# Moving the first gate, the splits of x and the last step's weight work in a gated delta-rule layer with feed-forward

## What was changed

- Gate of step 0: its projection (`project_gate`) goes from step 0 into the first build, in two other PSUM banks; its tanh on ScalarE stands at the end of the first build, its product on VectorE (`open_gate`) ahead of the Gram product in step 0. Within every gate, the matmuls with wg_hi now come before those with wg_lo. The row sums of the decays (crow) use a half of another bank.
- Splits of x for chunks 1 to 3: xb_hi is written by ScalarE (`high_x`) and xb_lo by GpSimd (`low_x`), both by VectorE before. The first wg_lo on GpSimd stands behind the spread of the first build.
- Last step: VectorE's `join_w(1)` stands ahead of the layer norm scale and of the split of the first feed-forward weights.
- Feed-forward: the last step's scaling, turning and output projection, and the parts behind them, stand two blocks later (of the last step's, all but its squares and its rms; x1 of chunks 2 and 3 one or two blocks later).

```diff
+            def project_gate(step, b):
+                c, bank = chunk(step), gate_bank(step, b)
+                wg_hi_done.wait(pe, group(step), 1)
+                parts = [(x[:, c, k, b, HALO:], wg_hi[:, k]) for x in (xb_hi, xb_lo) for k in range(KT)]
+                for n, (x, w) in enumerate(parts):
+                    mm(bank[:], lhsT=x, rhs=w, start=n == 0, stop=False)
+                wg_lo_done.wait(pe, group(step), 1)
+                for k in range(KT):
+                    last = mm(bank[:], lhsT=xb_hi[:, c, k, b, HALO:], rhs=wg_lo[:, k], start=False, stop=k == KT - 1)
+                last.then_inc(g_ready.sem, 1)
...
                     for b in range(B):
                         broadcast_rows(b)
+                    coef_done.wait(pe, 0, 1)
+                    project_gate(0, 0)
                     sum_decays()
+                    taps_done.wait(pe, 0, TILES)
+                    project_gate(0, 1)
...
-                if i == 5:
+                if i == 7:
                     for b in range(B):
                         o_done.wait(pe, LAST, b + 1)
                         turn_o(LAST, b, bankH[b])
-                if i == 8:
+                if i == 10:
                     project_out(LAST, 0)
                     project_out(LAST, 1)
...
+            def high_x(c):
+                if c == 1:
+                    act.wait_ge(ld_x, 16)
+                    act.wait_ge(xh_ready, 1)
+                fn(xb_hi[:, c], x_T[:, :, :, c * P:c * P + XW], ACT.Copy).then_inc(xh_ready, 1)
...
                 fn(w_hi[:, :, 2 * P:], w_raw[:, :, 2 * P:], ACT.Copy).then_inc(w_hi_done.sem, 1)
+                high_x(1)
                 tanh(kvT[0][:], 0, 2, 0)
...
                     tanh(qT[bp_][:, 2:4], 4, 2, build)
+                    if build + 1 < NC:
+                        high_x(build + 1)
...
                 if run and build is not None:
                     taps(1)
+                if chain == 0:
+                    open_gate(0)
                 if build is not None:
                     G = fill[FILL.index("G") % 3]
...
-                if finish and chain - 2 >= STEPS - NC:
+                if finish and build is not None and chain - 2 >= STEPS - NC:
                     norm1_scale(chain - 2)
+                if run:
+                    join_w(1)
                 if chain == LAST:
+                    norm1_scale(chain - 2)
                     ff_low(0)
-                if run:
-                    join_w(1)
-                    if chain == LAST:
-                        ff_low(1)
+                    ff_low(1)
...
                     if chain is None:
                         log_decays()
-                    if chain is None:
-                        split_x(1)
...
-                if run and build is not None and build + 1 < NC:
-                    split_x(build + 1)
...
-                if 3 <= i < 5:
-                    scale_o(LAST, i - 3)
-                if 6 <= i < 8:
-                    keep_ot(LAST, i - 6, bankH[i - 6])
+                if 5 <= i < 7:
+                    scale_o(LAST, i - 5)
+                if 8 <= i < 10:
+                    keep_ot(LAST, i - 8, bankH[i - 8])
...
+                if chain is None:
+                    low_wg(0)
...
+                if run and build is not None and build + 1 < NC:
+                    low_x(build + 1)
...
+            def low_x(c):
+                pool.wait_ge(xh_ready, c + 1)
+                pool.wait_ge(xb_ready, c)
+                tt(out=xb_lo[:, c], in0=x_T[:, :, :, c * P:c * P + XW], in1=xb_hi[:, c], op=ALU.subtract).then_inc(xb_ready, 1)
```

More of the change, by code:

```diff
@@ L334, in kinds @@
             if chain is not None:
-                used |= CHAIN - ({"KS0", "KS1"} if not stateful(chain) else set())
+                used |= CHAIN - ({"KS0", "KS1"} if not stateful(chain) else set()) - ({"g0", "g1"} if chain == 0 else set())
                 used |= FINISH if chain > 0 else set()
@@ L347, in conv_bank, with gate_bank @@
             return fill[FILL.index(tile) % 3]
+        def gate_bank(step, b):
+            return (bankO, bankH[1])[b] if step == 0 else fill[FILL.index(f"g{b}") % 3]
         def schedule(emit):
@@ L599, in join_h @@
                             o_done.wait(pe, last_step, lv + 1)
+                        elif lv == 1:
+                            gate_done.wait(pe, 0, B)
                     for b in range(B):
@@ L735, in emit @@
                         turn_x1(1)
[L736 to L746, removed]
+                    for b in range(B if chain else 0):
+                        claim(f"g{b}", chain, build)
+                        project_gate(chain, b)
                     for b in range(B if keeps_state(chain) else 0):
@@ L793, in sum_decays @@
                 coef_done.wait(pe, 0, 1)
-                mm(bankO[:, 0:P], lhsT=lg, rhs=tri, start=True, stop=True).then_inc(su["crow"], 1)
+                coef_done.wait(pe, 0, 2)
+                mm(bankY[0][:, P:2 * P], lhsT=lg, rhs=tri, start=True, stop=True).then_inc(su["crow"], 1)
                 for i, t in enumerate((tri, strict, ones)):
@@ L866, in _ @@
                         turn_o(LAST, b, bankH[b])
-                if i == 8:
+                if i == 10:
                     project_out(LAST, 0)
                     project_out(LAST, 1)
-                if i == 9:
+                if i == 11:
                     turn_x1(2)
-                if i == 14:
+                if i == 16:
                     turn_x1(3)
@@ L930, in keep_gram, with gate_tanh @@
                     .then_inc(gram_kept.sem, 1)
+            def high_x(c):
[3 more added lines that the diff above has]
+                fn(xb_hi[:, c], x_T[:, :, :, c * P:c * P + XW], ACT.Copy).then_inc(xh_ready, 1)
+            def gate_tanh(step, b, bank):
+                g_ready.wait(act, step, b + 1)
+                o_turned.wait(act, step - 1, b + 1)
+                fn(gated[:, b].rearrange("p h t -> p (h t)"), bank[:], ACT.Tanh, scale=0.5).then_inc(gtanh_done.sem, 1)
             def first_build():
@@ L953, in first_build @@
                 tanh(qT[0][:, 2:4], 4, 2, 0)
+                for b in range(B):
+                    gate_tanh(0, b, gate_bank(0, b))
             def square_o(step, b):
@@ L1111, in emit @@
                         x1_high(1)
[L1112 to L1116, removed]
+                    for b in range(B if chain else 0):
+                        gate_tanh(chain, b, gate_bank(chain, b))
                     for b in range(B if stateful(chain) and keeps_state(chain) else 0):
@@ L1151, in exp_decays @@
                 act.wait_ge(su["crow"], 1)
-                fn(crow[:], bankO[:, 0:P], ACT.Copy).then_inc(su["crow_kept"], 1)
+                fn(crow[:], bankY[0][:, P:2 * P], ACT.Copy).then_inc(su["crow_kept"], 1)
                 act.wait_ge(su["cum"], 1)
@@ L1195, in _ @@
                     square_o(LAST, i)
-                if 3 <= i < 5:
-                    scale_o(LAST, i - 3)
-                if 6 <= i < 8:
-                    keep_ot(LAST, i - 6, bankH[i - 6])
-                if i == 10:
+                if 5 <= i < 7:
+                    scale_o(LAST, i - 5)
+                if 8 <= i < 10:
+                    keep_ot(LAST, i - 8, bankH[i - 8])
+                if i == 12:
                     x1_high(2)
-                if i == 15:
+                if i == 17:
                     x1_high(3)
@@ L1208, in _, with open_gate @@
             tt, stt, ts = nc.vector.tensor_tensor, nc.vector.scalar_tensor_tensor, nc.vector.tensor_scalar
+            def open_gate(step):
+                for b in range(B):
+                    gtanh_done.wait(dve, step, b + 1)
+                    stt(out=gated[:, b].rearrange("p h t -> p (h t)"), in0=gated[:, b].rearrange("p h t -> p (h t)"), scalar=1.0,
+                        in1=gate_bank(step, b)[:], op0=ALU.add, op1=ALU.mult).then_inc(gate_done.sem, 1)
             def add_heads(step):
@@ L1357, in emit @@
                         sigmoids()
-                if finish and chain - 2 >= STEPS - NC:
+                if finish and build is not None and chain - 2 >= STEPS - NC:
                     norm1_scale(chain - 2)
-                if chain == LAST:
-                    ff_low(0)
                 if run:
                     join_w(1)
-                    if chain == LAST:
-                        ff_low(1)
+                if chain == LAST:
+                    norm1_scale(chain - 2)
+                    ff_low(0)
+                    ff_low(1)
                 if build is not None:
@@ L1422, in emit @@
                     x1_low(1)
-                if run:
[L1424 to L1428, removed]
+                if run and chain:
+                    open_gate(chain)
                 if build is not None:
@@ L1477, in log_decays @@
                 ts(lg, lg, 1.0 / 16.0, None, ALU.mult).then_inc(su["lg"], 1)
[L1479 to L1486, removed]
             dve.wait_ge(su["x0"], 16)
-            split_x(0)
```

(5 more changed lines are left out.)

## What the kernel has to compute

```python
qkv = silu(causal_dwconv(x @ qkv_w.T, conv_w))          # 4 taps
q = l2norm(q) * DK ** -0.5; k = l2norm(k)
alpha = exp(log_sigmoid(x @ gk_w.T) / 16); beta = sigmoid(x @ b_w.T)
for t in range(S):                                       # per batch and head
    state = state * alpha[t]
    delta = (v[t] - k[t] @ state) * beta[t]
    state = state + outer(k[t], delta)
    o[t] = q[t] @ state
g = x @ g_w.T
o = o * rsqrt(mean(o * o) + EPS) * out_norm_w * silu(g)
x = layernorm(x + o @ o_w.T)
x = layernorm(x + (silu(x @ w_gate.T) * (x @ w_up.T)) @ w_down.T)
```

## Where the time went without the edit

| what | before |
|---|---|
| median of 3 runs | 640.15 us (637.83 to 642.52) |
| the profiled execution | 641.7 us, span 639.9 us |
| TensorE busy | 578.6 us (90%) |
| VectorE busy | 530.2 us (83%) |
| ScalarE busy | 443.9 us (69%) |
| GpSimd busy | 307.2 us (48%) |
| granted TensorE clock, 36 to 48 us | 0.50 of full |
| granted TensorE clock, 530 to 540 us | 0.69 of full |
| TensorE busy, 530 to 540 us | 4.92 of 10 us |

### One profiled run, no edit

The page is one execution under the profiler, slowest core; times in us unless marked ns, Lnnn a source line. Parts: engine busy times, 40 slices in busy tenths (PEclk is TensorE's granted clock), DMA queues, the critical chain, the costliest instruction groups (busy, mean ns, idle before and its releaser), DMA issues.

```text
span 639.9 us, 15536 instructions
## 1 busy us (share of the span) xinstructions
PE 578.6 (90%) x5073; PEld 477.7 (75%) x5073; DVE 530.2 (83%) x2040; ACT 443.9 (69%) x1526; POOL 307.2 (48%) x376
## 2 busy tenths in 40 slices
PE   6568799999989999999899999998999896999995
PEld 6556677776867787768687877686778673999995
DVE  3987989898989899989798989898989986546554
ACT  3437688888776888887768888877688794552331
POOL 2535353836473638364736383647363623143332
PEclk9768999999999999999899999999999997999998
DMA  7332020001010101020111100010000040000000
GB/s 229 125 69 70 3 64 11 22 20 59 33 53 22 57 18 27 15 63 28 49 27 50 27 21 21 8 35 21 21 23 20 8 198 1 2 1 1 18 18 33
DMA packets 15536, 25.43 MB, mean 40 GB/s; under 512 B 4704, under 2 KB 9184, under 8 KB 15072
## 3 DMA queue, kind: packets, MB, share of 16 engines
q1 hardware_dynamic: 15456, 24.44, 13.0%
HBM read 21.75 MB, written 1.11 MB: 36 GB/s over the span
## 4 chain that ended last, share of the span: by engine, by line
issue 48%; POOL 30%; PE 17%; DVE 2%; ACT 1%; POOLq 1%; DMA 0%; SPq 0%; DVEq 0%; ACTq 0%
POOL sub L1602 8%; PE bank L827 6%; POOL gated L1678 4%; POOL rms L1584 3%; PE bank L843 3%; POOL DT L1612 3%; POOL spread L1628 3%; POOL kk L1660 2%; POOL HT L1642 2%; POOL sub L1650 2%; POOL spread L1633 1%; PE bank L505 1%; POOL wg_lo L1683 1%; PE bank L524 1%; PE bank L785 1%
## 5 line engine op out<-in xcount | busy, mean ns | idle before, releaser
L1269 DVE SCALAR_TENSOR_TENSOR conv<-bank,w_conv,conv 128x256 f32<-128x256 f32 x288 | 125.2, 478 | 15.0 <-ACT conv L887 13.3
L1667 POOL TENSOR_TENSOR HF<-zsub,cst 128x256 f32<-128x256 f32 x32 | 22.4, 721 | 156.9 <-DVE zsub L1311 156.9
L1307 DVE TENSOR_TENSOR zprod<-sub,zsub 128x20 f32<-128x20 f32 (+15 forms) x512 | 76.3, 191 | 0.0
L1311 DVE TENSOR_REDUCE zsub<-zprod 128x4 f32<-128x20 f32 (+15 forms) x512 | 74.8, 188 | 0.0
L887 ACT ACTIVATE conv<-bank,w_conv 128x256 f32<-128x256 f32 x96 | 44.5, 469 | 36.3 <-PE bank L505 28.9
L505 PE MATMUL bank<-xb_hi,w_hi 128*128 128x262 f32 x192 | 64.4, 335 | 5.8 <-ACT bank L1018 5.8
L524 PE MATMUL bank<-wo,OT 128*128 128x256 f32 x256 | 61.6, 385 | 0.0
L505 PE MATMUL bank<-xb_lo,w_hi 128*128 128x262 f32 x192 | 56.5, 294 | 0.0
L505 PE MATMUL bank<-xb_hi,w_lo 128*128 128x262 f32 x192 | 56.1, 292 | 0.0
L1642 POOL TENSOR_TENSOR HT<-HF,DT 128x512 f32<-128x512 f32 x32 | 40.1, 1272 | 30.8 <-ACT HF L1009 27.7
L1602 POOL TENSOR_TENSOR sub<-coef 128x256 f32<-128x256 f32 (+1 forms) x64 | 54.0, 863 | 0.0
(11 more groups left out here) (178 smaller groups left out, 1833.7 us busy)
## 6 DMA issues: line engine op xcount, KB each, us to landing
DT<-cum_rows SPq DMA_DIRECT2D x16, 512.0 KB, 4.9
w_raw<-wqkvT SPq DMA_DIRECT2D x3, 768.0 KB, 4.6
wg_raw<-wgT SPq DMA_DIRECT2D x4, 512.0 KB, 3.9
wo<-owT SPq DMA_DIRECT2D x4, 512.0 KB, 3.9
gx<-gram SPq DMA_DIRECT2D x16, 64.0 KB, 2.1
x_res<-xtok SPq DMA_DIRECT2D x2, 512.0 KB, 6.0
ff_all<-wgateT SPq DMA_DIRECT2D x1, 1024.0 KB, 4.7
ff_all<-wupT SPq DMA_DIRECT2D x1, 1024.0 KB, 6.8
```

The lines of the kernel that those rows point to most:

```text
L1269: stt(out=conv[:, m], in0=view[:, :, HALO - i:XW - i], scalar=w_conv[:, bj * TILES + m, TAPS - 1 - i:TAPS - i], in1=conv[:, m], op0=ALU.mu ...
L1307: tt(out=zprod[:, b, :, 0:t + 1], in0=sub[:, b, :, t, 0:t + 1], in1=zsub[:, b, :, 0:t + 1], op=ALU.mult).then_inc(z_prod.sem, 1)
L1311: nc.vector.tensor_reduce(zsub[:, b, :, t + 1], zprod[:, b, :, 0:t + 1], AX.X, ALU.add)\
```

## Measured

Faster: a run takes 1.1% less time than it did.

The kernel after takes 633.15 us, median of 4 runs (630.74 to 635.43), against 640.95 us before (637.83 to 642.52, 4 runs): 7.8 us less, ratio 0.9892, 95% interval 0.9847 to 0.9936. Timed a second time on another chip it took 632.94 us against 640.27 us, ratio 0.9888 (0.9861 to 0.9916).

What follows compares the result with a forecast made beforehand. Limits were taken to be VectorE's serial work in the first steps and one TensorE wait in the last; 3.4 + 1.3 + 4 + 1 = 9.7 us, from 640.15 to 630.5 us, 8 times in 10 between 625.5 and 636 us.

Steps and rivals of the forecast that it cites:

- The last step, forecast 4 us: Last step: with W of level 32 written first, its matmuls start some 3.9 us sooner; counted as 4 us.
- the product PT would be the next limit: Last step: two subtractions back to back ahead of PT make it the next limit, but it comes earlier than before.
- The three splits of x, forecast 3.4 us: First build, steps 0 and 1: splits of x (0.43 + 0.70 us) leave VectorE three times, about 3.4 us.
- which have room: Splits of x: ScalarE and GpSimd can take the work VectorE does just ahead of the solve.
- The gate of step 0, forecast 1.3 us at no cost to TensorE: Step 0: the gate's 1.28 us of VectorE leaves the solve for idle time ahead of the Gram product; 1.3 us.
- its matmuls fall into holes of TensorE and cost nothing: Gate of step 0: its moved matmuls fill TensorE's holes, at no cost.
- a higher clock as a chance of the shorter hole before step 0: Before step 0: a shorter TensorE hole may bring a higher clock there and more gain; no size given.
- The head as a whole, forecast 4.7 us: First build, steps 0 and 1: splits of x, 3.4 us, and gate of step 0, 1.3 us.
- The feed-forward, forecast 1 us: Feed-forward: two blocks later rms is ready, ScalarE's 2.4 us wait ends, about 1 us of TensorE idle time goes.

## Review

### Why the prediction came out as it did

**Main cause of the outcome.** The kernel became 7.8 us faster (640.95 to 633.15 us), and most of it is one wait in the last step. VectorE used to write W of level 32, which the next matmuls need, only behind the norm's scale, which waits for GpSimd, and a 2.28 us subtraction of feed-forward weights, and TensorE stood idle for 4.31 us. With W first it stands idle for 0.64 us, and the stretch from the last HF (GpSimd's write at the end of each build) to the feed-forward shrank from 36.3 to 31.3 us. With that edit alone the kernel took 635.27 us against 641.26 us, 6.0 us faster (ratio 0.9914, interval 0.9881 to 0.9948). With the edits of the head alone (first build and steps 0 and 1: gate, splits of x, first wg_lo) it was 3.1 us faster, where 4.7 us had been forecast.

**The last step, forecast 4 us: right in mechanism, sized low.** The prediction said that the matmuls of level 32 would start 3.9 us sooner and that the product PT would be the next limit behind the two subtractions. Both happened: the wait fell by 3.7 us and PT now follows the second subtraction directly. The stretch gained 5.0 us in the first pair of traces; the kernels with the new order have 31.3 to 31.8 us there, two with the old order have 36.3 and 37.1 us. The 1.3 us beyond the wait are in part TensorE's clock: in before it fell to the lower level at the end of the long wait, at 533.7 us, and the query-key matmuls took 3.78 us, against 1.98 us after at the full clock. How large that part is was not measured apart: with the wait gone the clock still fell at 531 us in two of the five traces, and these have 31.8 us for the stretch where the other three have 31.3 to 31.4 us. The Trainium skill, page "TensorE: Matmul & The Clock Gate", section "HAM oscillation — how this bites in real kernels", describes this: a wait re-throttles the array, and the next batch of matmuls starts at the slow clock. The three traces with the long wait agree (each has such a fall, at 525 to 534 us); the two falls at 531 us came behind a wait of 0.64 us for W.

**The three splits of x, forecast 3.4 us: about 2.1 us came, and one step failed.** The prediction moved 1.13 us of VectorE three times to ScalarE and GpSimd, "which have room". ScalarE took 0.64 us and GpSimd 1.3 to 1.75 us for one. In the first build the way from the Gram product to the solve became 1.07 us shorter by it, and in step 1 the way from the matmuls that turn HF to the third HF 1.0 us (30.38 us in before, 29.41 and 29.43 us in two traces after). In step 0 it brought nothing: GpSimd now subtracts at 58.68 us, just as VectorE's solve begins, and the solve's first two products take 1.33 us instead of 0.23 us. That GpSimd has idle time does not say that its work leaves VectorE alone.

**The first wg_lo, not in the forecast: 0.6 us.** The diff also moved GpSimd's subtraction wg_lo, which had run beside an operation of VectorE with two SBUF inputs and stretched it from 0.28 to 1.82 us. With that one instruction moved alone, the way from the Gram product to the solve took 12.11 us instead of 12.71 us; it is not the full 1.5 us, because another operation of VectorE now stands beside GpSimd's next subtractions and takes 1.21 us instead of 0.29 us. The first HF came 2.2 us earlier in the first pair of traces, of which 1.07 us are the split, 0.6 us this, and 0.5 us an earlier start of the Gram product, which the second trace of the changed kernel does not have. The Trainium skill, page "SBUF — State Buffer", section "Who interferes with whom", says that an operation of VectorE with two SBUF inputs and one of GpSimd that reads SBUF share a port, and that the later one blocks until the earlier has ended. The trace agrees: VectorE's operation ended at 19.11 us, just behind wg_lo's end at 18.96 us. In the last step it is the other way round: GpSimd's two HT took 6.18 us beside the two subtractions and 2.53 us before, which cost nothing, as they ended at 537.5 us and were needed at 540.5 us.

**The gate of step 0, forecast 1.3 us at no cost to TensorE: not found in the total.** The prediction held that its product would go from the solve into idle time of VectorE, and it did: with everything else changed and the gate put back whole, step 0's solve up to the second HF took 10.29 us, against 8.59 us with the gate moved. Yet the kernel with the gate put back took 632.54 us against 632.94 and 633.15 us. The step "its matmuls fall into holes of TensorE and cost nothing" is the weak one. They cost nothing where they went. But where they had stood they had kept TensorE busy up to the second HF; without them it was idle for 3.5 us in two traces and 2.3 us in a third, and its clock fell in step 1 in all three, against none in the three traces that keep the old order of gate and splits. A long fall is dear: step 1 took 33.74 us with about 10 us of low clock and 31.65 us with 3 to 4 us of it, in two executions of the same kernel. That the missing matmuls cause the fall is not shown. With the gate back the clock fell too, for 6.9 us behind a hole of 2.5 us, and the old order kept it up behind one of 2.3 us. With 12 unread matmuls put into the hole, the hole was 0.9 us, the clock stayed full, and the kernel took 631.03 us against 632.94 us; but from the turning of HF on, its step 1 (29.40 us) was no quicker than with a short fall, its added matmuls delayed that step by 1.1 us, and step 0 happened to be faster in that trace, so how much of the difference is theirs is open. The prediction had named a higher clock as a chance of the shorter hole before step 0 and did not ask the same of the hole that the move would open.

**The head as a whole, forecast 4.7 us: 3.1 us (0.9962, interval 0.9940 to 0.9984).** By the traces 1.7 us of it came in the first build, 0.6 us of that unforeseen, so that the gate and the splits of steps 0 and 1 together brought about 1.4 us where 3.6 us had been forecast (1.3 + 2.3). The blocked solve takes 1.1 us of the difference; the rest fits falls of the clock in step 1, of 0 to 2.1 us each. How much of step 0 is clock and how much is work can't be split finely from these runs: it took 32.2 or 34.2 us with the old head and 30.9 or 32.3 to 32.4 us with the new one.

**The feed-forward, forecast 1 us: 0.5 us.** ScalarE's 2.4 us wait for rms is gone, and TensorE, which had been busy for 8.79 us of 560 to 570 us, is busy for all 10.00. But in 580 to 590 us it is busy for 8.45 us where it had been for 9.43: most of the hole went with the moved work, to later blocks. The stretch went from 83.1 to 82.6 us.

**The sum.** 9.7 us were forecast. By parts it is 5.0 us for the last step (1 us more than forecast), 3.1 us for the head (1.6 us less) and 0.5 us for the feed-forward (0.5 us less), 8.6 us; the two timings of the whole gave 7.8 and 7.3 us, with intervals some 2 to 3 us to each side, so the parts and the whole agree. By the timing of the last step's edit alone, 6.0 us (3.3 to 7.6), the parts come to 9.6 us, which the intervals of parts and whole together allow as well. The sum came near in part by luck: the last step's 1 us more, and 0.6 us from wg_lo that nobody had counted, stand against 1.1 us lost in step 0's solve and a gate that can't be seen.

### What to carry to other kernels

Before moving an operation to an engine that has room, look at what runs beside it in its new place: here GpSimd's subtraction took VectorE as long in step 0's solve (1.1 us) as the move had saved. Before taking matmuls out of a stretch, look at what TensorE does there next; work that costs nothing in its old place may help to keep the clock up, though these runs do not prove it. When a kernel is made of waits like these, one trace is one draw: compare stretch by stretch, with the granted clock beside each, in at least two traces before giving a difference of 1 or 2 us a cause. And the cheapest gain is the oldest one: an instruction that another engine waits for goes ahead of those that nobody waits for yet.

### What the runs showed of the hardware

- One fall of TensorE's clock in a single step of the middle costs 1.0 to 1.1 us (30.7 us for a step without, 31.7 us with), while one as short in step 1 cost nothing (29.41 and 29.43 us from the turning of HF to the third HF, 29.40 us without a fall), and one of 10 us there cost 2.1 us. Which steps have one differs between executions: before had one of them at 305 to 309 us, after had three at 174, 430 and 495 us. The Trainium skill, page "TensorE: Matmul & The Clock Gate", section "What's actually happening", says that the monitor's window runs freely and does not restart with the kernel, which would make the falls a matter of phase; no run here shows the window itself, but falls that move between executions of one kernel agree with it. The executions of before (637.83 to 643.15 us over all chips) spread by more than any of the smaller terms of this change.
- Three operations of VectorE with two SBUF inputs took longer where they ran beside a subtraction on GpSimd: 1.82 us instead of 0.28 us, 1.21 us instead of 0.29 us, and the solve's first two products 1.33 us instead of 0.23 us.
- The same 24 small float32 matmuls of the logits, starting at 9.7 to 10.1 us, took 5.16 us in four traces (before, the last step alone, after's second, the gate back) and 2.8 to 3.2 us in the four others. The windows give a granted clock of 1.00 there, but a trace's first record of the clock begins only at 18.3 to 18.8 us in the four slow ones and at 9.6 to 10.8 us in the four quick ones, so that 1.00 is no reading for the slow ones. The two groups fit a lower clock ahead of the first record; no record says it. With the slow matmuls the first HF of the changed kernel came at 35.35 us, with the quick ones at 34.96 us.
